# A decoder layer on one core: inputs loaded and split a slot sooner, and attention scores written as four column tiles of 32

**Profile.** The page is one execution under the profiler, slowest core; times in us unless marked ns, Lnnn a source line. Parts: engine busy times, 40 slices in busy tenths (PEclk is TensorE's granted clock), DMA queues, the critical chain, the costliest instruction groups (busy, mean ns, idle before and its releaser), DMA issues.

```text
span 456.3 us, 18150 instructions
## 1 busy us (share of the span) xinstructions
PE 385.5 (84%) x7780; PEld 287.1 (63%) x7780; DVE 320.6 (70%) x934; ACT 223.9 (49%) x400; POOL 171.7 (38%) x167
## 2 busy tenths in 40 slices
PE   3429696689599999999999999999979998797892
PEld 1106464466477777767776777777667786675671
DVE  2494464366558768876988698868887688398874
ACT  3314255344446466646665666564625556624330
POOL 8429352417401623262236323634535240222122
PEclk9658998799979999999999999999989999999897
DMA  7482728733773177416743583356331812000001
GB/s 225 144 258 75 233 104 202 165 96 101 150 205 105 51 148 184 125 50 139 165 111 105 127 187 84 97 143 108 106 62 40 175 41 59 4 4 0 24 1 46
DMA packets 26591, 50.74 MB, mean 111 GB/s; under 512 B 3984, under 2 KB 17040, under 8 KB 24976
## 3 DMA queue, kind: packets, MB, share of 16 engines
q1 hardware_dynamic: 26160, 48.77, 41.9%
q10 hardware_dynamic: 352, 0.82, 0.6%
HBM read 34.63 MB, written 14.68 MB: 108 GB/s over the span
## 4 chain that ended last, share of the span: by engine, by line
PE 66%; DVE 14%; DMA 5%; issue 5%; ACT 3%; POOL 3%; SPq 2%; ACTq 1%; POOLq 0%; DVEq 0%
PE bank L546 13%; PE bank L654 12%; PE bank L591 7%; PE bank L482 6%; PE bank L622 6%; PE bank L600 6%; PE bank L484 5%; PE bank L483 5%; DMA q_rowsB<-scratch_qB 3%; DVE moe L1093 3%; PE bank L537 2%; DVE stats L1004 2%; DVE neg_maxB L981 1%; PE bank L610 1%; SPq L280 1%
## 5 line engine op out<-in xcount | busy, mean ns | idle before, releaser
L821 ACT ACTIVATE probs<-bank 128x512 f32<-128x512 f32 x128 | 69.5, 596 | 47.3 <-PE bank L546 46.1
L1093 DVE SCALAR_TENSOR_TENSOR moe<-bank,gate,moe 128x128 f32<-128x128 f32 x256 | 72.0, 344 | 14.7 <-PE bank L654 13.7
L654 PEld LDWEIGHTS bank<-w,act_h 128*128 128x128 f32 x576 | 73.2, 194 | 11.3 <-ACT act_h L840 4.6
L654 PE MATMUL bank<-w,act_h 128*128 128x128 f32 x576 | 76.5, 281 | 2.6 <-ACT act_h L840 2.5
L840 ACT ACTIVATE act_h<-bank 128x512 f32<-128x512 f32 x72 | 41.7, 592 | 70.5 <-PE bank L484 70.0
L600 PE MATMUL bank<-probs,den_ones 128*32 128x64 f32 x2048 | 55.9, 222 | 4.5 <-issue 4.3
L981 DVE TENSOR_REDUCE neg_maxA<-bank 128x8 f16<-128x512 f32 x64 | 41.1, 688 | 19.9 <-PE bank L546 19.8
L981 DVE TENSOR_REDUCE neg_maxB<-bank 128x8 f16<-128x512 f32 x64 | 41.2, 689 | 18.4 <-PE bank L546 18.4
L600 PEld LDWEIGHTS bank<-probs,den_ones 128*32 128x32 f32 x2048 | 40.4, 112 | 6.0 <-issue 6.0
L622 PE MATMUL bank<-wo,ctx_s 128*64 128x128 f32 x512 | 33.6, 287 | 3.3 <-DVE ctx_s L997 3.1
L622 PEld LDWEIGHTS bank<-wo,ctx_s 128*64 128x64 f32 x512 | 29.6, 143 | 5.6 <-DVE ctx_s L997 4.2
(11 more groups left out here) (171 smaller groups left out, 764.2 us busy)
## 6 DMA issues: line engine op xcount, KB each, us to landing
q_rowsA<-scratch_qA SPq DMA_DIRECT2D x8, 384.0 KB
q_blockA<-scratch_qA SPq DMA_DIRECT2D x32, 96.0 KB
k_rowsA<-scratch_kA SPq DMA_DIRECT2D x8, 384.0 KB
k_blockB<-scratch_kB SPq DMA_DIRECT2D x16, 192.0 KB
q_rowsB<-scratch_qB SPq DMA_DIRECT2D x8, 384.0 KB
q_blockB<-scratch_qB SPq DMA_DIRECT2D x16, 192.0 KB
k_rowsB<-scratch_kB SPq DMA_DIRECT2D x8, 384.0 KB
k_blockA<-scratch_kA SPq DMA_DIRECT2D x24, 96.0 KB
```

Of the source, the lines that this page charges most:

```text
L654: mm = pe.matmul(to[:, t * P:(t + 1) * P], source[:, t * P:(t + 1) * P], w2[:, e, :], start=True, stop=True)
L821: act.activation(probs[:, t % 2, half * 512:half * 512 + 512], place["t", a, n, t, half][:, :], ACT.Exp, scale=SCALE).then_inc(probs_ready ...
L1093: ins = dve.scalar_tensor_tensor(out=moe[:, n % 2, t, :], in0=place["expert", n, e][:, t * P:(t + 1) * P], scalar=gate[:, n % 2, t, column ...
```

**Starting point.**

| what | value |
|---|---|
| time, median of three | 456.47 us |
| the profiled execution: its own time, its span | 458.93 us, 456.3 us |
| TensorE busy in the span, matmuls | 385.5 us (84%), 7780 |
| VectorE, ScalarE, GpSimd busy | 320.6, 223.9, 171.7 us |
| line L546 (all scores) in the chain that ended last | 13% of the span |
| TensorE busy in 0 to 10, 10 to 20, 20 to 30, 30 to 40 us | 3.42, 2.88, 5.80, 4.81 us |
| TensorE busy in 140 to 180, 180 to 220, 220 to 260 us | 39.37, 38.02, 38.68 us |
| the chain at 73.80 us | 10.31 us on the DMA of q_rowsB |
| DMA share in 70 to 80 and 80 to 90 us | 0.91, 0.84 |

**Reference program.**

```python
x = _layernorm(x + _L0_attn_ref(x, w_qkv, w_out))            # A: 16 heads of 8
x = _layernorm(x + _L0_xattn_ref(x, ctx_1024, ctx_1024, ...)) # B: rope on q, k; each query sees keys up to itself
x = _layernorm(x + _L0_ffn_ref(x, ...))                       # 8 experts, top 2, and a shared gated expert

# in A and B
scores = jnp.einsum('bihd,bjhd->bhij', q, k) * scale
weights = jax.nn.softmax(scores, axis=-1)
attn = jnp.einsum('bhij,bjhd->bhid', weights, v)
```

**Patch.** The change has three parts. The inputs of A1 and A2 get buffers of their own (`x2t16`, which the experts use later), the one of B's last group but one takes `xt16`; each input is loaded one slot sooner. ScalarE makes the high half in the third step of the slot's loop of tiles, and GpSimd makes the low half ahead of the norm rows; its sum `x1b` moves to the next slot. `half_scores` uses four stationary tiles of 32 columns where it used two of 64. The order of the stacking transfers in the SyncE queue and two zero fills of VectorE move too.

```diff
-            if (a, n) == ("A", 1):
-                return x1t16[:, 1]
-            if (a, n) == ("B", NG - 1):
+            if a == "A" and n in (1, 2):
+                return x2t16[:, n - 1]
+            if (a, n) == ("B", NG - 2):
                 return xt16[:]
...
             def slot(s):                                    # SyncE
-                u, v, w, after = unit(s), unit(s + 1), unit(s + 2), unit(s + 3)
-                if after:
-                    load_input(*after)
+                u, v, w, later = unit(s), unit(s + 1), unit(s + 2), unit(s + 4)
+                waits = later and unit(s + 3)[0] == later[0]
+                if later and not waits:
+                    load_input(*later)
...
-                if u and v and u[0] == v[0]:
+                if v and (s == -1 or (u and u[0] == v[0])):
                     stack_for_t(*v, "q")
                     stack_for_t(*v, "k")
+                if w and a == "A":
+                    if n == 0:
+                        sp.wait_ge(zeroed[a], ZERO_FILLS[a])
+                    stack_for_scores(a, n, "q")
+                    if n not in BY_SCALAR:
+                        stack_for_scores(a, n, "k")
...
+                if waits:
+                    load_input(*later)
...
             def slot(s):                                    # GpSimd
                 if w and w[0] == "B":
                     rope_sum_and_lo(w[1], "k", 1)
+                if after:
+                    input_lo(*after)
+                if before and before[0] == "A":
+                    add_out_bias(before[1])
+                if w and w[0] == "B":
                     rope_sum_and_lo(w[1], "q", 2)
                 if done is not None:
                     norm_rows(done, "C", moe[:, done % 2], moe[:, done % 2])
-                if after:
-                    input_lo(*after)
                 if u and u[0] == "A":
                     n = u[1]
                     norm_rows(n, "A", res["A"][:], res["A"][:])
...
             def half_scores(dst, t, half, a, rows, blocks):
                 n_g, width = H // HEADS_IN[a] // 2, HEADS_IN[a] * S
                 for gg in range(n_g):
                     g = n_g * half + gg
-                    for b in range(2):
-                        lo = t * P + 64 * b
-                        mm = pe.matmul(dst[64 * b:64 * b + 64, gg * width:gg * width + width],
-                                       rows[a][:, g, lo:lo + 64], blocks[a][:, :, g, lo:lo + 64],
+                    for c in range(4):
+                        lo = t * P + 32 * c
+                        b = t * P + 64 * (c // 2)
+                        mm = pe.matmul(dst[32 * c:32 * c + 32, gg * width:gg * width + width],
+                                       rows[a][:, g, lo:lo + 32], blocks[a][:, :, g, b:b + 64],
                                        start=True, stop=True, skip_group_check=True)
...
             def slot(s):                                    # ScalarE, in the loop over t
+                    if t == 2 and after:
+                        input_hi(*after)
...
-                if after:
-                    input_hi(*after)
                 silus(s, 1)
```

More of the change, by code:

```diff
@@ L323, in slot @@
                         spill(a, n, "k")
[L324 to L328, removed]
                     else:
@@ L342, in slot @@
                     stack_for_scores(a, n, "q")
-                if w and not (v and v[0] == a):
+                if w and s > -2 and not (v and v[0] == a):
                     stack_for_t(a, n, "q")
                     stack_for_t(a, n, "k")
+                if waits:
+                    load_input(*later)
                 if v and v[0] == "A":
@@ L363, in _ @@
                 sp.dma_start(dst[:], src).then_inc(loaded, 16)
+            load_input("A", 1)
             slot(-2)
@@ L406, in norm_rows, with add_out_bias @@
                                    ALU.mult).then_inc(normed[j], 1)
+            def add_out_bias(n):
+                if n == 0:
+                    pool.wait_ge(out_bias_ready, 1)
+                pool.wait_ge(normed["A"], n + 1)
+                if n >= 3:
+                    pool.wait_ge(res_ready["B"], n - 2)
+                pool.tensor_tensor(x1b[:, n % 3], res["A"][:], out_bias.to_broadcast([P, TILES, D]),
+                                   ALU.add).then_inc(biased, 1)
             def slot(s):
                 u, v, w, after = unit(s), unit(s + 1), unit(s + 2), unit(s + 3)
+                before = unit(s - 1)
                 done = normed_at(s)
@@ L420, in slot @@
                     norm_rows(n, "A", res["A"][:], res["A"][:])
[L421 to L427, removed]
                 if u and u[0] == "B":
@@ L755, in input_hi @@
                 act.wait_ge(in_loaded[a], 16 * n + 16)
-                if (a, n) == ("A", 2):
+                if (a, n) == ("A", 3):
                     act.wait_ge(v_written["A"], 1)
+                elif (a, n) == ("B", NG - 2):
+                    act.wait_ge(v_written["A"], NG)
                 elif (a, n) == ("B", NG - 1):
-                    act.wait_ge(v_written["A"], NG)
-                elif n > 0 and (a, n) != ("A", 1):
+                    act.wait_ge(v_written["B"], NG - 2)
+                elif n > 0 and not (a == "A" and n < 3):
                     act.wait_ge(v_written[a], n)
@@ L844, in turned_hi @@
                 act.wait_ge(x_turned[a], n + 1)
-                if a == "A" and n == 1:
-                    act.wait_ge(v_written["A"], 2)
+                if a == "B" and n < 2:
+                    act.wait_ge(v_written["A"], n + 2)
                 if a == "A" and n >= 2:
@@ L1171, in sum_out_bias @@
                    .then_inc(out_bias_ready, 1)
+            dve.memset(q_rows["A"][96:128], 0.0).then_inc(zeroed["A"], 1)
+            dve.memset(k_rows["A"][96:128], 1.0).then_inc(zeroed["A"], 1)
             dve.wait_ge(w_hi_ready, 1)
@@ L1177, in _ @@
             slot(-2)
-            dve.memset(q_rows["A"][96:128], 0.0).then_inc(zeroed["A"], 1)
-            dve.memset(k_rows["A"][96:128], 1.0).then_inc(zeroed["A"], 1)
             dve.wait_ge(first_in, 32)
```

**Outcome.** After the change the kernel takes 482.47 us (median of 4 runs, 474.84 to 487.08), the kernel before 456.09 us beside it (median of 4, 454.94 to 460.23). The profiled execution took 481.47 us, its span is 479.5 us. The prediction was 442 us.

What follows compares the result with a forecast made beforehand. The prediction took TensorE to bound the slots from 140 us on, VectorE close behind, and waits to bound them before 100 us. From 456.5 us it took 9 for scores and 5.5 for inputs: 442 us, range 434 to 451.

Steps and rivals of the forecast that it cites:

- The 1,536 added matmuls should be free: Scores in tiles of 32: at 14 ns each, four abreast, 32 matmuls would fill 0.44 us, as 16 of 64 columns do.
- The price of changing the width of the stationary tiles: Slots' loop on TensorE: about 0.13 us per width change, about seven changes a slot gone, 14.6 us over 16 slots.
- 9 had been counted: Scores' gain in us, counted below 14.6 because VectorE's maxima and the early waits on DMA hide some.
- The inputs: Earlier loads and splits of inputs: 6.4 us of waits leave the chain, some may be given back, 5.5 us counted.
- two waits: On the chain: GpSimd's split of A2's input, 3.33 us, and 3.10 us of waiting ahead of B0's projection.
- the giving back on a transfer: Inputs: the 10.31 us transfer of q_rowsB, at a DMA share of 0.9, may give back some of the 6.4 us.
- The stated way to slower: Score blocks, 128 or 256 moving columns: not four abreast, each takes twice 0.43 us, up to 55 us more; slower: 0.07.

**Why the prediction was wrong.**

The main cause: TensorE ran out of instructions. Four score tiles in place of two add 1,536 matmuls to the densest stretch of the kernel, and the instruction queue, which brings 256 instructions at a time and in no run started two blocks less than 3.2 us apart, can't keep up there. TensorE's idle time that the profile puts down to issue rose from 9.4 us, of which 3.1 are a wait of another kind, to 42.3 us. Counted in TensorE's instructions, all but one of these stops, before and after, come at the same place in a block of 256, and each ends 1.2 to 1.6 us behind the end of a block's fetch. With the tiles changed alone the kernel took 481.07 us beside 454.88; with tiles as wide as before but as many matmuls, made by halving the moving columns, it took 478.2 us beside 453.65.

The Trainium skill, "Runtime: NRT & Kernel Launch", section "Instruction fetch mechanics", gives blocks of 16 KiB or 256 instructions on a DMA queue of the sequencer's own; the trace agrees: 3,072 instructions more, 12 packets more. It also says that the fetch is hidden because instructions are issued more slowly than they are filled in; here it is not, by 42 us of stops, and the measurement decides.

Point by point:

- "The 1,536 added matmuls should be free" is the step that failed. It priced them by how fast the array takes them (14 ns each, from products of 32 columns) and never by what brings them. The 14 ns held: 16 products of 32 columns still take 0.22 us, and 45 score matmuls, 16 of 256 moving columns and 29 of 128, take 0.84. But that pace had been seen only for 64 matmuls at a time between scores that were slower per matmul. Before, a step of the loop was 88 matmuls in 1.00 + 0.36 + 3 x 0.22 = 2.02 us, 128 in 2.9 us; that was already faster than blocks come, and the kernel before had 6.3 us of such stops. After, it is 128 in 2.0 us.
- The price of changing the width of the stationary tiles, 0.13 us, was read rightly. Behind a run of scores without a stop, 16 context products take 0.22 us after and no longer 0.36. With the tiles alone, 34.6 us more of stops made the kernel only 26.2 us longer, so by an estimate that takes a us of stop to cost one us, some 8.4 us were won, where 9 had been counted; the wide tiles with halved matmuls, which save no change of width, lost 24.55 us with 22.9 us more of stops. The Trainium skill, "TensorEngine Tiling (Array Packing)", section "Key Properties", says that changing the tiling mode drains TensorE; the trace fits it, with 0.14 us at such a change and none where scores of 32 columns in fp16 meet products of 32 in fp32.
- The inputs, counted at 5.5 us for two waits that leave the chain, brought 4.6 with the old tiles: with the new order of inputs alone the kernel took 450.3 us beside 454.88. Both waits left the chain, as forecast. But two copies of VectorE came onto it, 4.61 and 4.32 us long, which took 1.22 and 2.28 us off the chain before; the forecast had put the giving back on a transfer, so that the size came out so near is in part luck. On top of the new tiles no gain of the inputs is seen.
- The stated way to slower, tiles of 32 columns not running four abreast, did not happen. The kernel ended slower by another way.
- Part of the loss can be bought back by taking instructions out elsewhere. With the matmuls that sum the exponentials merged two by two (1,024 fewer, the same columns streamed; half of the heads then get their neighbour's sum), tiles of 32 took 461.28 us instead of 481.07, still more than the 454.88 of before, while the same merging with tiles of 64 brought only 6.0 us, from 454.88 to 448.86.
- The place of the added matmuls matters, not their number alone: 720 more in the experts' hidden products, some 55 ns apart, made it 458.65 us beside 453.65 with 10.1 us of issue waits, against 9.4; where these 5.0 us went isn't shown.

A stop may cost more than itself where the clock falls behind it. TensorE's timeline of after at 400 us (start us, us, engine line op out<-in xcount, idle before; L494 to L496 are projections):

```profile
399.86 0.53 PE L614 MATMUL bank<-probs,den_ones 128*32 128x64 f32 x10 [2.02 <-issue]
...
401.91 0.63 PE L495 MATMUL bank<-x2t,w 128*128 128x512 f16 x1
402.33 0.63 PE L496 MATMUL bank<-x2t,w 128*128 128x512 f16 x1
402.76 0.63 PE L494 MATMUL bank<-x2t,w 128*128 128x512 f16 x1
...
405.75 0.38 PE L494 MATMUL bank<-x2t,w 128*128 128x512 f16 x1
405.97 0.38 PE L495 MATMUL bank<-x2t,w 128*128 128x512 f16 x1
```

The granted clock is 1.00 from 395 to 399.8 us. Behind 2.02 us of standing still it is 0.50 (1.2 GHz) from 399.9 to 403.2 us, and matmuls of 512 columns start 0.42 to 0.43 us apart; then, to 406.5 us, it is 0.99 (2.4 GHz), and at 405.75 us they start 0.22 us apart. No run here separates this from the stops themselves. The mean granted clock of the profiled executions was 0.931 after and 0.938 before: short of full, 33 us of 479.5 against 28 of 456.3, an estimate that leaves it at most some 5 us of the loss.

What stays open: whether the blocks would come faster with less other traffic on the DMA engines. At five stops of after, 14.3 of the 42 us, the block's fetch started 2.8 to 5.6 us behind the mark 256 instructions earlier, where the median is 1.24, and ahead of two of them the DMA share was 0.97; no run took that traffic away.

**What to carry to other kernels.**

Price an added matmul twice: by its columns, and by its two instructions. If a stretch of several blocks uses 256 instructions in less time than the instruction queue's packets stand apart (here 3.2 us at best, about 4 in a row), expect it to stop for instructions, however well the tiles pack. Look for "issue" in front of matmuls, and count TensorE's instructions ahead of each such stop: here the count left 193 or 194 by 256 in 150 of 157 cases, which tells these stops from others. Compare the packets of the instruction queue too, before choosing smaller tiles. Whether smaller tiles pay where the same stretch loses as many matmuls elsewhere, no run shows: with 1,536 added and 1,024 taken away the kernel still took 461.28 us beside 454.88.

**What the runs showed that was not expected.**

The stops fall on the same instruction in kernels of different tile widths: the count of instructions ahead, not the work at hand, sets them. Over all eight kernels 150 stops came at a remainder of 193 or 194 by 256, each 1.15 to 1.70 us behind the end of a block's fetch.

Fills of VectorE and GpSimd that came to overlap got in each other's way. VectorE's timeline (start us, us, engine line op out<-in xcount), first two lines before the change, then the same copies after:

```profile
30.71 1.22 DVE L1165 COPY k_rowsB<-masks 64x4096 f16<-64x4096 f16 x1
31.84 2.28 DVE L1165 COPY q_blockB<-masks 64x8192 f16<-64x8192 f16 x1
...
31.34 4.61 DVE L1181 COPY k_rowsB<-masks 64x4096 f16<-64x4096 f16 x1
35.88 4.39 DVE L1181 COPY q_blockB<-masks 64x8192 f16<-64x8192 f16 x1
```

Before, beside the first copy GpSimd stood idle, and beside the second it was GpSimd's split for A2 that took long, 3.33 us, where it takes 1.16 after. After, the first ends 1.1 us behind the end of GpSimd's fill of k_rowsB (29.33 + 5.54 = 34.87), the second 2.1 us behind that of v_blockB (38.13): each looks as if it ran in its old time once GpSimd was done. The Trainium skill, "SBUF — State Buffer", section "SBUF: two separate sides", describes a port pair that the two engines lock for whole instructions; these ends agree with it. In the kernel with the inputs alone both slow copies lie on the chain that ended last, with 4.61 and 4.32 us, 5.4 us more than the same copies took before. No run took the overlap away, so how much of the inputs' gain it ate was not measured.
